# Gated cross attention on one core: another order of the opening and of the first group

## The edit

SyncE loads `wc` in three pieces (chunk 0, chunk 1, chunks 2 and 3) between the chunks of the head (`w` and the first group's `x`), then `mt`, and `wx` last. TensorE folds `wc` chunk by chunk between and behind the chunks of the first query; the gate products of `x` come behind the first scores. The second group's `x` is split by chunks of the contraction, not by batches, and the second query waits chunk by chunk. ScalarE and VectorE get an order of their own for the first group, and SyncE issues the block swap of the second group ahead of the first store. The arithmetic and the number of instructions of each kind stay the same, but for the forms of the loads of `wc` (two before, three after). `split_head`, `split_wc`, `split_wx` and `split_one_a` are the former loop bodies as functions.

```diff
+                if first:
+                    swap_blocks(g + 1)
                 store(g, 0)
-                if left > 1:
+                if left > 1 and not first:
                     swap_blocks(g + 1)
                 if left > 2:
                     sp.wait_ge(m_lo_done, g + 1)
                     load_m(g + 2)
                 store(g, 1)
...
-            for c in range(DC):
-                sp.dma_start(head_raw[:, c, :], head[c]).then_inc(ld_head[c], 16)
+            load_head(0)
+            load_wc(0, slice(0, 1))
+            load_head(1)
+            load_head(2)
+            load_wc(1, slice(1, 2))
+            load_head(3)
+            load_wc(2, slice(2, DC))
+            load_mt(0)
             for h in range(2):
                 pair = slice(2 * h, 2 * h + 2)
                 sp.dma_start(wx_raw[:, pair, :], w_gate_t[:, pair, :]).then_inc(ld_wx[h], 16)
-            load_mt(0)
-            for h in range(2):
-                pair = slice(2 * h, 2 * h + 2)
-                sp.dma_start(wc_raw[:, pair, :], w_gate_t[:, DC + 2 * h:DC + 2 * h + 2, :]).then_inc(ld_wc[h], 16)
             load_m(0)
...
+            split_head(0)
+            split_wc(0)
+            split_head(1)
+            split_head(2)
+            split_wc(1)
+            split_head(3)
+            split_wc(2)
+            split_wc(3)
+            split_mt(0, reuse=False)
+            split_q(0)
             for c in range(DC):
                 act.wait_ge(ld_wx[c // 2], 16)
                 hi(wx_hi[:, c, :], wx_raw[:, c, :]).then_inc(wx_hi_done, 1)
-            split_q(0)
-            split_mt(0, reuse=False)
-            for c in range(DC):
-                act.wait_ge(ld_wc[c // 2], 16)
-                hi(wc_hi[:, c, :], wc_raw[:, c, :]).then_inc(wc_hi_done, 1)
             split_m(0, reuse=False)
-            softmax(0)
-            act.wait_ge(ld_xt[1], 16)
-            for b in range(2):
-                split_xt1(b)
-            split_first_at()
-            for b in range(2, GB):
-                split_xt1(b)
             for k in range(EC):
                 act.wait_ge(wa_made, k + 1)
                 hi(wa_hi[:, k, :], ps_ctx[k][:, :]).then_inc(wa_hi_done, 1)
+            softmax(0)
+            split_xt1(0)
+            split_xt1(1)
+            split_first_at()
+            split_xt1(2)
+            split_xt1(3)
+            split_one_a(0)
+            split_one_a(1)
             act.wait_ge(ld_wt, 16)
             hi(wt_hi[:, :, :], wt_raw[:, :, :]).then_inc(wt_hi_done, 1)
-            slots(0, 0, loads=(1, 1), first=True)
+            split_mt(1)
+            split_one_a(2)
+            split_one_a(3)
+            split_q(1)
+            softmax(1)
+            tanh(0, 0)
+            square(0, 0)
+            split_xt(2, 0, 0, 1)
+            tanh(0, 1)
+            square(0, 1)
+            split_xt(2, 0, 1, 1)
+            split_m(1)
+            split_at(1)
+            tanh(0, 2)
+            split_xt(2, 0, 2, 1)
+            square(0, 2)
+            tanh(0, 3)
             slots(1, 1, loads=(1, 2))
...
+            def first_slots():
+
+                sum_a(0, 0)
+                split_xt1(1)
+                sum_a(0, 1)
+                split_xt1(2)
+                split_xt1(3)
+                for k in range(EC):
+                    dve.wait_ge(wa_hi_done, k + 1)
+                    lo(wa_lo[:, k, :], ps_ctx[k][:, :], wa_hi[:, k, :]).then_inc(wa_lo_done, 1)
+                sum_a(0, 2)
+                split_a(0, 0)
+                sum_a(0, 3)
+                dve.wait_ge(wt_hi_done, 1)
+                lo(wt_lo[:, :, :], wt_raw[:, :, :], wt_hi[:, :, :]).then_inc(wt_lo_done, 1)
+                split_mt(1)
+                split_q(1)
+                split_a(0, 1)
+                split_a(0, 2)
+                softmax_bias(1)
+                dve.wait_ge(ld_bias, 16)
+                dve.wait_ge(ld_gain, 16)
+                add_bias(0, 0, reuse=False)
+                split_a(0, 3)
+                normalise(1)
+                dve.wait_ge(wt_lo_done, 1)
+                transpose_blocks(1)
+                weigh(0, 0)
+                fuse(0, 0, 0, 1)
+                add_bias(0, 1, reuse=False)
+                split_xt(2, 0, 0)
+                weigh(0, 1)
+                fuse(0, 1, 0, 1)
+                finish(0, 0, stores=False)
+                add_bias(0, 2)
+                split_m(1)
+                split_at(1)
+                split_xt(2, 0, 1)
+                weigh(0, 2)
+                fuse(0, 2, 0, 1)
+                finish(0, 1, stores=False)
+                split_xt(2, 0, 2)
+                add_bias(0, 3)
+                weigh(0, 3)
...
+            split_head(0)
+            split_wc(0)
+            split_head(1)
+            split_head(2)
+            split_wc(1)
+            split_head(3)
+            split_wc(2)
+            split_wc(3)
             dve.wait_ge(mt_hi_done, 1)
             lo(mt[:, :, :, 1, :], mt_raw[:, :, :, :], mt[:, :, :, 0, :]).then_inc(mt0_lo_done, 1)
-            for c in range(DC):
-                dve.wait_ge(wc_hi_done, c + 1)
-                lo(wc_lo[:, c, :], wc_raw[:, c, :], wc_hi[:, c, :]).then_inc(wc_lo_done, 1)
-                if c == 1:
-                    softmax_bias(0)
-                elif c == 2:
-                    normalise(0)
+            split_q(0)
+            split_wx(0)
+            split_wx(1)
+            softmax_bias(0)
+            split_wx(2)
+            normalise(0)
+            split_wx(3)
             dve.wait_ge(m_hi_done, 1)
             lo(m_lo[:, :, :], m_raw[:, :, :], m_hi[:, :, :]).then_inc(m0_lo_done, 1)
             split_first_at()
-            for b in range(GB):
-                split_xt1(b)
-            slots(0, 0, 1, first=True)
+            split_xt1(0)
+            first_slots()
...
             def stage_q(g, p, first=False):
                 if first:
-                    pe.wait_ge(xt1_lo_done, GB)
+                    pe.wait_ge(a_sum_done, 1)
                 else:
                     pe.wait_ge(xt_lo_done, GB * g)
-                pe.wait_ge(a_sum_done, GB * g - 2)
+                    pe.wait_ge(a_sum_done, GB * g - 2)
                 for k in range(EC):
+                    if first and k:
+                        pe.wait_ge(a_sum_done, 2)
                     for c in range(DC):
+                        if first and k == 0:
+                            pe.wait_ge(xt1_lo_done, c + 1)
                         last = product(ps_q[k][:, :], (w_hi[:, c, chunk(k)], w_lo[:, c, chunk(k)]),
                                        (xt_hi[:, p, c], xt_lo[:, p, c]), c == 0, c == DC - 1)
                     last.then_inc(q_made, 1)
...
+            def fold(c):
+
+                pe.wait_ge(wc_lo_done, c + 1)
+                for k in range(EC):
+                    last = product(ps_ctx[k][:, :], (w_hi[:, c, chunk(k)], w_lo[:, c, chunk(k)]),
+                                   (wc_hi[:, c], wc_lo[:, c]), c == 0, c == DC - 1)
+                    if c == DC - 1:
+                        last.then_inc(wa_made, 1)
...
-            stage_first_q()
-            gate_x(0, 0, 0, free=False)
+            first_q(0)
+            fold(0)
+            first_q(1)
+            first_q(2)
+            fold(1)
+            first_q(3)
+            fold(2)
+            fold(3)
+            stage_scores(0, first=True)
+            gate_x(0, 0, 0, range(2), free=False)
             gate_x(0, 0, 1, range(2), free=False)
-            stage_scores(0, first=True)
-            stage_wa(range(3))
+            gate_x(0, 0, 0, range(2, 3), free=False)
             pe.wait_ge(constants, 3)
             first_transpose()
-            stage_wa(range(3, DC))
             gate_x(0, 0, 1, range(2, 3), free=False)
+            gate_x(0, 0, 0, range(3, DC), free=False)
+            gate_x(0, 0, 1, range(3, DC), free=False)
             pe.wait_ge(m0_lo_done, 1)
             stage_a(0)
-            gate_x(0, 0, 1, range(3, DC), free=False)
             slots(0, 0, first=True)
```

More of the change, by code:

```diff
@@ L116, in gated_cross_attention @@
         ld_head = [sem(f"ld_head{c}") for c in range(DC)]
-        ld_wc = [sem("ld_wc01"), sem("ld_wc23")]
+        ld_wc = [sem("ld_wc0"), sem("ld_wc1"), sem("ld_wc23")]
         ld_wx = [sem("ld_wx01"), sem("ld_wx23")]
@@ L162, in _, with load_head, load_wc @@
         def _(sp):
+            def load_head(c):
+                sp.dma_start(head_raw[:, c, :], head[c]).then_inc(ld_head[c], 16)
+            def load_wc(n, chunks):
+                sp.dma_start(wc_raw[:, chunks, :],
+                             w_gate_t[:, DC + chunks.start:DC + chunks.stop, :]).then_inc(ld_wc[n], 16)
             def load_xt(g, p):
@@ L338, in tanh, with slots @@
                 act.activation(row[:, b % 2], row[:, b % 2], ACT.Tanh, scale=0.5).then_inc(tanh_done, 1)
-            def slots(g, p, loads=None, first=False, last=False, split=True):
-                if not (first or last):
+            def slots(g, p, loads=None, last=False, split=True):
```

(82 more changed lines are left out.)

## The computation

```python
memory_proj = jnp.einsum('bme,de->bmd', memory, W_mem)
scores = jnp.einsum('bnd,bmd->bnm', hidden_states, memory_proj) / jnp.sqrt(jnp.float32(D))
attn = jax.nn.softmax(scores, axis=-1)
memory_context = jnp.einsum('bnm,bmd->bnd', attn, memory_proj)
gate_input = jnp.concatenate([hidden_states, memory_context], axis=-1)
gate = jax.nn.sigmoid(jnp.einsum('bnf,df->bnd', gate_input, W_gate) + b_gate)
fused = hidden_states + gate * memory_context
return _rmsnorm(fused, norm_w)
```

## Where the time went without the edit

| | |
|---|---|
| median of 3 runs | 270.06 us |
| the profiled execution, its time / its span | 269.79 / 268.0 us |
| TensorE (PE) busy | 259.5 us (97%) |
| VectorE (DVE) busy | 210.9 us (79%) |
| ScalarE (ACT) busy | 123.9 us (46%) |
| DMA, 8 to 32 us | engines busy throughout, 376 to 428 GB/s in each 4 us |

### One profiled run, no edit

The page is one execution under the profiler, slowest core; times in us unless marked ns, Lnnn a source line. Parts: engine busy times, 40 slices in busy tenths (PEclk is TensorE's granted clock), DMA queues, the critical chain, the costliest instruction groups (busy, mean ns, idle before and its releaser), DMA issues.

```text
span 268.0 us, 3831 instructions
## 1 busy us (share of the span) xinstructions
PE 259.5 (97%) x1276; PEld 217.7 (81%) x1276; DVE 210.9 (79%) x360; ACT 123.9 (46%) x282; POOL 30.8 (12%) x71
## 2 busy tenths in 40 slices
PE   8899999999999999999999999999999999999991
PEld 4688788788888888888888888888888888888891
DVE  4889988898878787896968968887868968677564
ACT  4877444552553544453454534634544524333322
POOL 1000010210112110201112100111112101111120
PEclk9999999999999999999999999999999999999999
DMA  6999922307631193305723084302533061212112
GB/s 204 416 417 377 384 84 100 139 0 270 280 90 67 77 376 124 133 0 194 318 78 117 39 317 192 117 39 97 216 117 117 2 232 45 76 42 78 39 42 78
DMA packets 15854, 41.08 MB, mean 153 GB/s; under 512 B 1760, under 2 KB 5600, under 8 KB 13920
## 3 DMA queue, kind: packets, MB, share of 16 engines
q1 hardware_dynamic: 15696, 40.77, 40.2%
q10 hardware_dynamic: 144, 0.13, 0.1%
HBM read 30.67 MB, written 10.22 MB: 153 GB/s over the span
## 4 chain that ended last, share of the span: by engine, by line
PE 79%; DVE 11%; issue 3%; ACT 3%; DMA 2%; SPq 0%; POOL 0%; POOLq 0%; DVEq 0%
PE ps_gate L668 14%; PE ps_gate L667 14%; PE ps_gate L669 14%; PE ps L673 5%; PE ps L674 5%; PE ps_ctx L669 4%; PE ps_ctx L668 4%; PE ps_ctx L667 4%; PE ps L667 4%; PE ps L669 4%; PE ps L668 4%; DMA x_rows<-head_dram 2%; DVE xt_lo L431 1%; DVE row L518 1%; DVE row L511 1%
## 5 line engine op out<-in xcount | busy, mean ns | idle before, releaser
L667 PE MATMUL ps_gate<-wx_hi,xt_hi 128*128 128x512 f32 (+1 forms) x128 | 49.5, 387 | 0.0
L668 PE MATMUL ps_gate<-wx_lo,xt_hi 128*128 128x512 f32 (+1 forms) x128 | 49.5, 387 | 0.0
L669 PE MATMUL ps_gate<-wx_hi,xt_lo 128*128 128x512 f32 (+1 forms) x128 | 49.4, 386 | 0.0
L338 ACT ACTIVATE row<-row 128x512 f32<-128x512 f32 x31 | 19.6, 632 | 53.0 <-DVE row L504 53.0
L263 POOL TENSOR_TENSOR safe_sq<-mean_sq,eps 128x1 f32<-128x1 f32 x31 | 9.6, 309 | 226.4 <-ACT squares L332 226.4
L332 ACT ACTIVATE squares<-row 128x512 bf16<-128x512 f32 x31 | 19.5, 630 | 32.3 <-DVE row L518 32.3
L511 DVE SCALAR_TENSOR_TENSOR row<-row,ps_ctx 128x512 f32<-128x512 f32 x31 | 21.3, 686 | 16.8 <-ACT row L338 16.8
L504 DVE TENSOR_TENSOR row<-ps_gate,bias 128x512 f32<-128x512 f32 x31 | 21.1, 682 | 13.0 <-PE ps_gate L669 12.3
L669 PEld LDWEIGHTS ps_gate<-wx_hi,xt_lo 128*128 128x128 f32 x128 | 24.0, 188 | 4.9
L667 PEld LDWEIGHTS ps_gate<-wx_hi,xt_hi 128*128 128x128 f32 x128 | 24.1, 188 | 4.5
L668 PEld LDWEIGHTS ps_gate<-wx_lo,xt_hi 128*128 128x128 f32 x128 | 24.1, 188 | 4.4
(11 more groups left out here) (112 smaller groups left out, 523.8 us busy)
## 6 DMA issues: line engine op xcount, KB each, us to landing
x_rows<-x_dram SPq DMA_DIRECT2D x8, 1024.0 KB, 5.0
out_dram<-result SPq DMA_DIRECT2D x31, 256.0 KB, 2.0
xt_raw<-x_t_dram SPq DMA_DIRECT2D x7, 1024.0 KB, 7.1
mt_raw<-mem_t_dram SPq DMA_DIRECT2D x8, 512.0 KB, 7.5
m_raw<-mem_dram SPq DMA_DIRECT2D x8, 512.0 KB, 3.3
blocks_dram<-spare SPq DMA_DIRECT2D x7, 256.0 KB, 2.0
spare<-blocks_dram SPq DMA_DIRECT2D x28, 64.0 KB, 1.9
x_rows<-head_dram SPq DMA_DIRECT2D x4, 384.0 KB, 4.6
```

Of the source, the lines that this page charges most:

```text
L338: act.activation(row[:, b % 2], row[:, b % 2], ACT.Tanh, scale=0.5).then_inc(tanh_done, 1)
L667: pe.matmul(dst, left[0], right[0], start=first, stop=False)
L668: pe.matmul(dst, left[0], right[1], start=False, stop=False)
L669: return pe.matmul(dst, left[1], right[0], start=False, stop=end)
```

## A guess before measuring

Behind its first 28 us the kernel was taken as TensorE-bound, so only earlier idle time could be won: 0.95 + 0.55 + 0.5 (earlier block swap) - 0.3 = 1.7 us, giving 268.4 us, between 267.6 and 269.8.

## Measured

The edit cost 0.6% of the run time.

| | before | changed |
|---|---|---|
| median of 20 runs | 269.82 us | 272.16 us |
| lowest to highest | 269.54 to 270.49 us | 270.27 to 272.54 us |
| ratio, 95% interval | | 1.006 (1.0046 to 1.0074) |
| profiled execution, its time / its span | 269.79 / 268.0 us | 272.23 / 270.3 us |

A forecast was written before the change was run, and what follows sets the result against it.

The forecast's parts named there:

- the gaps of the opening and of the second group: TensorE's early idle time: closing the first two gaps wins 0.95 us, the one before the second attention product 0.55 us.
- a gap of 0.25 us for the first attention: Ahead of the first transposes: fewer gate triples lie behind the scores, so a gap of 0.3 us opens, subtracted.
- what it wins there should reach the end undiminished, as nothing later waits for a fixed time: After the opening: TensorE's idle time won before its busy stretch of 60 to 260 us carries through to the end.
- scores end at about 17.4 as before: First group's scores on TensorE: they end at about 17.4 us, unchanged, with five gate triples behind them instead of six.
- The load of `wc`: Loads at the start: 256 KB ahead of chunks 1 and 2 delays them by about 0.6 us at 420 GB/s.
- The rival named beforehand: VectorE, at 24 to 36 us, delivers late in its new order; TensorE waits 1 us at two operations: 270.8 us.
- A slower kernel of any kind: Whole kernel: the outcome of a slower time than before, given a chance of 0.07.

The follow-up runs named there:

- the one with the fillers: The changed kernel plus eight matmuls of zeros in TensorE's wait ahead of the third query; 270.51 us, ratio 1.0017 against the kernel before.

## Afterwards

### Why the prediction was wrong

The forecast was 268.4 us, a gain of 1.7 us; the kernel took 272.16 us against 269.82, in two groups of executions at 270.43 and 272.34 us.

*Right: the gaps of the opening and of the second group close.* TensorE's idle 0.76 us for the third chunk of the first query, 0.41 us ahead of the second query and 0.55 us ahead of the second group's attention product are all gone, and a gap of 0.25 us for the first attention opened where 0.3 us were priced. At the second group's attention product TensorE stood at 50.42 us instead of 51.77: 1.35 us of the 1.7 us had been won. In the first gap there is some luck: the first six matmuls took 2.2 us in this execution and 1.5 us in that of the kernel before. With a faster start, in the kernel with the first scores one fold earlier, TensorE waited 0.18 us for the second chunk instead.

*Wrong, and the step that failed: "what it wins there should reach the end undiminished, as nothing later waits for a fixed time".* TensorE's busy row from 60 to 260 us was read as if TensorE waited for nothing once the gaps at the start were closed. VectorE was followed only up to the first bias sum and the swapped blocks. Left out was the sum of the second group's attention product that frees a PSUM bank for the third query. It had little slack even before: done at 55.41 us, wanted at 56.50. TensorE coming 1.35 us earlier eats all of that slack, and with the sum as early as before the gain would have been 1.1 us at most; but VectorE came later, at 57.0 us. TensorE waited 1.89 us, and the gain of 1.35 us became a loss of 0.64 us. That wait for VectorE is the main cause of the slower kernel, in both groups of executions: by itself it costs the 0.6 us of the lower group, and the fall of the clock in the upper one comes of it.

*What makes VectorE late* are both halves of the change, each by itself enough.

In the changed kernel the new order of the first group sets the time. The second group's score sums stand ahead of the first batch's bias, weighing and fusing. VectorE idles 0.69 us for scores that TensorE has not made, and afterwards needs 21.0 us to the end of the attention sum where it needed 18.2. With the new order and the opening of before, the wait is again there, 1.86 us, and the kernel takes 272.48 us against 269.9 (270.72 and 270.81 us in its faster executions).

The new opening with the first group's old order does not save the gain either: that kernel took 271.31 us against 269.9. VectorE ran 1.39 us late throughout, at the second attention sum too, and TensorE waited 0.7 us for the low part of the second query and 1.3 us for the second group's transposed attention. So without the new order the wait ahead of the third query is gone, and two others of 2.0 us together stand before it. The two costs do not add, because in the new order VectorE waits for the second group's scores in any case: the changed kernel's lower group is at +0.6 us, not at the sum.

*Also wrong: "scores end at about 17.4 as before".* They ended 0.9 us later, and VectorE's first score sum began at 17.58 us instead of 16.68. The load of `wc` was to delay the next chunks by about 0.6 us. In the five traces with the new opening ScalarE took up the second chunk at 6.39 to 7.29 us, where it had been 4.83: 1.6 to 2.5 us later. TensorE began that chunk at 8.26 to 8.54 us, waiting for it in two of the five and held up by its own slow first matmuls in the others. In the changed kernel it then had 36 matmuls ahead of the scores; in the kernel before, at the same time (8.29 us), 30.

*Not foreseen: the clock.* In 11 of 20 executions the time is higher by another 1.9 us. In the profiled one of these the granted clock stands at half, 1.2 GHz, from 57.5 to 61 us, just behind the 1.89 us of idle TensorE, which ended at 57.14 us: 1.70 us lost. With matmuls of zeros put into the idle time and nothing else altered, ten runs took 269.8 to 270.92 us, and none was in the upper group; with real matmuls there instead none of eight was. So the idle time is what makes that group. The Trainium skill, "TensorE: Matmul & The Clock Gate", section "What's actually happening", says of the array's clock that "the default state is throttled, and activity releases the throttle"; the trace agrees: half speed behind the idle time, full speed again at 61 us, while TensorE worked on without a break. Nearly the same idle time, 1.86 us with the opening of before and 1.87 us with the first scores one fold earlier, left the clock at 1.00 in two other profiled executions, so why it falls in one execution and not in the next stays open.

*The rival named beforehand*, VectorE late in its new order and TensorE waiting 1 us at two places, was the right engine, but at the wrong operations: in the changed kernel `wa_lo`, `wt_lo`, `q_lo` and the first bias sum all came in time. That its price, 270.8 us, lies near the lower group is luck. A slower kernel of any kind had been given a chance of 0.07.

*The loss can be undone at that one wait.* With the gate products of `x` of the second batch moved ahead of the third query, so that TensorE has real work in VectorE's late time, the kernel took 269.1 us against 269.98 (ratio 0.9967, 0.9952 to 0.9982). That is half of the gain forecast; 0.45 us of the rest went into a wait for the transposed attention in the third group.

### What to carry to other kernels

A gap closed early is worth only what the other engines can follow. Take each wait of the leading engine up to the steady stretch, and write down how long before it its releaser was ready in the old trace. The smallest such slack caps the gain, unless its releaser comes earlier too, and is the first place to look for a new wait; here it was 1.1 us at the third query. When the order of an in-order engine is changed, look at what stands behind its waits: ready work put behind a wait for a later stage cannot fill that wait, and is still to do when it ends (here 21.0 us of it instead of 18.2). Test the halves of a change apart before one of them is blamed: here each alone made VectorE late. And a new idle stretch on TensorE can cost about its own length again in clock, here 1.70 us behind 1.89; independent work placed there returned nearly all of both.

### What the runs showed of the hardware

In the profiled execution of the changed kernel the granted clock fell to half 0.4 us after TensorE had taken up work again behind 1.89 us of idleness, and stood there until 61 us. Two other profiled executions had 1.86 and 1.87 us of idleness at the same place and no fall.

At the very start TensorE comes to its full pace at a different time in each execution. Of the real matmuls the first and the seventh started at 4.52 and 5.98 us in the kernel before, at 4.67 and 6.88 in the changed one, at 4.59 and 6.80 in the one with the opening of before and at 4.48 and 7.17 in the one with the fillers, all behind the same eight warming matmuls from 1.20 us on. Between slow ones the starts lie about 0.4 to 0.5 us apart, between fast ones 0.23; the profile's granted clock reads 1.00 all the while, so here the spacing is the better sign. In the kernel before none of the first six was slow, with the fillers all six were. The Trainium skill, "TensorE: Matmul & The Clock Gate", section "What's actually happening", calls the number of slow matmuls at the start of a kernel "run-variable"; these traces agree. With the new opening little of it reaches the scores, because after a faster start TensorE waits for the query's second chunk: TensorE began the first scores at 16.42 us in the changed kernel, 16.70 with the fillers and 16.62 with the real work moved, though the seventh matmul had started at 6.88, 7.17 and 6.68 us.
